# Gate computation split into halves, base products and late constants moved, in a gated-delta attention plus expert kernel

**Profiler page.** One profiled execution on the slowest core, in us unless ns is written; L12 is line 12 of the kernel. 1 busy time (PEld: TensorE's weight loads), 2 busy tenths in 40 slices (PEclk: granted clock), 3 DMA queues, 4 the chain that ended last, 5 costly groups with the idle time before them and its releaser, 6 DMA issues.

```text
span 325.5 us, 8062 instructions
## 1 busy us (share of the span) xinstructions
PE 257.5 (79%) x2167; PEld 216.4 (66%) x2168; DVE 248.1 (76%) x979; ACT 209.4 (64%) x729; POOL 156.1 (48%) x234
## 2 busy tenths in 40 slices
PE   0868297599666768999999988476899999999960
PEld 0325276477555557899989888341499999989950
DVE  3899997468899962379999999966178777777860
ACT  2086674399799942558897686563477777677720
POOL 6065562487486010033476766787034444444450
PEclk9965659599999967999999999857899999999995
DMA  7720000000000250000012722143323233333200
GB/s 199 193 83 1 0 2 0 0 3 1 0 0 4 62 198 2 2 0 3 19 52 70 275 81 69 41 141 111 85 76 99 83 95 90 99 85 90 81 30 0
DMA packets 20211, 20.57 MB, mean 63 GB/s; under 512 B 7616, under 2 KB 18116, under 8 KB 19920
## 3 DMA queue, kind: packets, MB, share of 16 engines
q1 hardware_dynamic: 17392, 13.78, 15.3%
q0 software_dynamic: 2784, 6.37, 5.5%
HBM read 12.56 MB, written 8.01 MB: 63 GB/s over the span
## 4 chain that ended last, share of the span: by engine, by line
PE 43%; DVE 27%; ACT 14%; issue 7%; DMA 3%; POOL 1%; SPq 1%; ACTq 1%; DVEq 0%
PE bank L1648 11%; PE bank L1658 10%; DVE h_all L886 5%; PE bank L1430 2%; ACT kd_all L710 2%; ACT wkbe_all L708 2%; ACT vb_all L717 2%; DMA x_all<-x 2%; PE bank L1526 2%; PE bank L1365 2%; PE bank L1533 2%; DVE ring L1085 2%; DVE h_all L894 1%; DVE h_all L891 1%; DVE st L871 1%
## 5 line engine op out<-in xcount | busy, mean ns | idle before, releaser
L606 POOL DMA_INDIRECT out<-h_all,vb_all x39 | 38.2, 978 | 52.7 <-DVE h_all L1304 51.2
L1658 PE MATMUL bank<-m_all,h_all 128*128 x312 | 42.3, 278 | 2.6 <-ACT h_all L837 1.2
L1648 PE MATMUL bank<-vb_all,rk_all 128*128 128x128 f32 x312 | 43.3, 282 | 0.0
L1283 DVE TENSOR_SCALAR h_all<-bank,b_sb 128x128 f32<-128x128 f32 x78 | 23.9, 347 | 24.5 <-PE bank L1648 18.0
L1658 PEld LDWEIGHTS bank<-m_all,h_all 128*128 128x128 f32 x312 | 37.9, 191 | 4.7 <-issue 4.6
L1648 PEld LDWEIGHTS bank<-vb_all,rk_all 128*128 128x128 f32 x312 | 37.8, 191 | 0.1
L589 POOL DMA_INDIRECT bucket<-work,slot_i x32 | 32.0, 1001 | 8.0 <-issue 7.7
L1365 PE MATMUL bank<-ones_bf,ident_bf 128*128 128x512 bf16 x93 | 32.0, 493 | 4.6 <-DVE h_all L894 2.3
L580 POOL TENSOR_TENSOR ring<-ring,mods 128x256 f32<-128x256 f32 x16 | 11.6, 726 | 43.7 <-DVE ring L1085 43.7
L830 ACT ACTIVATE vb_all<-bank,ln_b_sb,ln_g_sb 128x128 f32<-128x128 f32 x39 | 17.9, 459 | 20.5 <-PE bank L1640 18.1
L826 ACT ACTIVATE rk_all<-rkT_all 128x512 f32 x39 | 24.5, 633 | 6.7 <-issue 6.3
(11 more groups left out here) (253 smaller groups left out, 821.2 us busy)
## 6 DMA issues: line engine op xcount, KB each, us to landing
vb_all<-bucket SPq DMA_DIRECT2D x39, 130.0 KB, 2.1
x_all<-x SPq DMA_DIRECT2D x8, 256.0 KB, 5.4
rkT_all<-w_t SPq DMA_DIRECT2D x1, 2048.0 KB, 7.6
m_all<-w_t SPq DMA_DIRECT2D x1, 2048.0 KB, 8.5
bucket<-blank SPq DMA_DIRECT2D x1, 1040.0 KB, 5.7
out<-h_all,vb_all POOLq DMA_INDIRECT x39, 2.3
bucket<-work,slot_i POOLq DMA_INDIRECT x32, 2.8
h_all<-b SPq DMA_DIRECT2D x1, 512.0 KB, 4.3
```

Source lines behind the costliest of these rows:

```text
L606: pool.indirect_dma_start(out=out_rows, out_offset=bass.IndirectOffsetOnAxis(ap=tile_rows[u][:, COL_ID:COL_ID + 1].bitcast(U32), axis=0), ...
L1283: ins = dve.tensor_scalar(hidT[u % 2][:, c * P:(c + 1) * P], bank[2 + u % 2][:, c * P:(c + 1) * P], b1_sb[:, c:][:, bass.ds(e // P, 1)], 0 ...
L1648: ins = pe.matmul(bank[2 + 2 * half + u % 2][:, at * P:(at + 1) * P], w1_tile[:, u % 4, c * P:(c + 1) * P], zT[u % 2], start=True, stop=True)
L1658: ins = pe.matmul(bank[6 + u % 2][:, 0:D], hidT[u % 2][:, c * P:(c + 1) * P], w2_rows[:, c * D:][:, bass.ds(e, D)], start=(c == 0), stop=( ...
```

**Starting point.**

| quantity | value |
|---|---|
| median of 3 runs | 326.97 us (326.44 to 327.51) |
| profiled execution, own time | 327.68 us |
| span of its profile | 325.5 us |
| mean granted TensorE clock | 0.89 of full |
| busy PE / PE weight load / DVE / ACT / POOL | 257.5 / 216.4 / 248.1 / 209.4 / 156.1 us |

**Computes.**

```python
# x (2, 2048, 128); D = 128, one head, 8 experts of width 512
mod = (silu(c) @ wmod).reshape(2, 6, 1, 128)
sa, ca, ga, sb, cb, gb = (mod[:, i] for i in range(6))
ga = (2 * (ga >= 0) - 1) * maximum(abs(ga), 0.25)
gb = (2 * (gb >= 0) - 1) * maximum(abs(gb), 0.25)
h = layernorm(x) * (1 + ca) + sa
x = x + ga * attention(h)
h = layernorm(x) * (1 + cb) + sb
x = x + gb * experts(h)

# attention(h): per token
v = h @ W_write.T; gate = sigmoid(h @ W_gate.T); beta = sigmoid(h @ W_beta.T)
decay = -exp(A_log) * softplus(h @ W_alpha.T + dt_bias)
rk = h / norm(h); wk = rk shifted by one token
dec = cumsum(decay within a chunk)
M = strict_lower((beta * wk) @ wk.T * exp(dec_i - dec_j))
A = inverse(eye + M); v = A @ (beta * v); wcd = A @ (beta * wk * exp(dec))
# recurrence over the chunks
v_new = v - wcd @ S
o = (rk * exp(dec)) @ S + lower(rk @ wk.T * exp(dec_i - dec_j)) @ v_new
S = S * exp(dec_last) + (wk * exp(dec_last - dec)).T @ v_new
result = h + (o * gate) @ W_out.T

# experts(h): each token goes to the expert of its largest affinity to 8 centroids
e = argmax(h @ centroids.T); alpha = sigmoid(aff[e])
out = h + alpha * (relu(layernorm_e(h) @ w1[e].T + b1[e]) @ w2[e].T + b2[e])
```

**Patch.**

- The gates and decays are computed in two halves of 16 tiles, with logits, decay sums and decay rows in separate PSUM banks. The first half is computed behind the last h (before the last two copies of transposed rk on VectorE); the second half's steps stand in the first rounds of the m loop.
- GpSimd's base products wait until a later piece of h has been normalised (`s_n1`).
- Reading the upper modulation rows moves between the second and third piece of h. The clearing of the elimination's right side moves to GpSimd. The bound on the sixth modulation row, its difference and the routing constants move behind the third 64-wide join copy; the scaled output weights move ahead of the first.
- The idle products of the front and those of the last four steps of the pipelined recurrence are gone.
- The first four row starts of the expert loads are read into registers ahead of the wait for the last scatters, and the first `up` product is issued before the second transposed tile.

```diff
@@ -339,6 +340,18 @@
...
+        def half_tiles(h):
+            return slice(h * (NT // 2), (h + 1) * (NT // 2))
+        def logit_bank(h):
+            return bank[2 + 4 * h]
+        def decay_sums(h, which):
+            return bank[5 - 2 * h][:, which * NT:which * NT + NT // 2]
+        def dec_rows(h):
+            return bank[7 - 5 * h][0:3 * Q, 0:P]
         def rkT_bank(g):
@@ -437,17 +450,24 @@
...
+            def first_row(k):
+                return sp.value_load(sched_i[0:1, bass.ds(k, 1)], min_val=0, max_val=E * REGION)
+            def load_from(r, u):
+                sp.dma_start(tile_rows[u], bucket[bass.ds(r, P), :]).then_inc(s_load[u], 16)
+            def load(k, u):
+                load_from(first_row(k), u)
             sp.wait_ge(s_blank, 32)
             sp.wait_ge(s_rows, 1)
-            for r in range(RING):
-                n_sc = len(range(r, NCH, RING)) * B
-                sp.wait_ge(s_sc[r], 16 * n_sc)
-            def load(k, u):
-                r = sp.value_load(sched_i[0:1, bass.ds(k, 1)], min_val=0, max_val=E * REGION)
-                sp.dma_start(tile_rows[u], bucket[bass.ds(r, P), :]).then_inc(s_load[u], 16)
-            for u in range(UNROLL):
+            firsts = [first_row(u) for u in range(4)]
+            for n in range(NCH - RING, NCH):
+                sp.wait_ge(s_sc[n % RING], 16 * B * (n // RING + 1))
+            for u in range(4):
+                load_from(firsts[u], u)
+            for u in range(4, UNROLL):
                 load(u, u)
@@ -520,16 +540,17 @@
...
                 pool.wait_ge(s_h, g + 1)
+                pool.wait_ge(s_n1, min(g // 2 + 2, 4))
...
-            pool.wait_ge(s_tok, 1)
             pool.wait_ge(s_rk, NG)
...
             for n in range(NCH):
+                pool.wait_ge(s_tok, 1 + n // (NCH // 2))
                 ts = slice(2 * n, 2 * n + 2)
@@ -543,6 +564,11 @@
...
             pool.wait_ge(s_rke, NCH)
+            pool.wait_ge(s_mod, 2)
+            pool.memset(x_blk, 0.0).then_inc(s_xclear, 1)
+            pool.wait_ge(s_xclear, 1)
+            pool.memset(work[:, 1024:2048][:, 0:1024:Q + 1], 1.0).then_inc(s_xclear, 1)
+            pool.wait_ge(s_xclear, 2)
             diagonal_blocks(0, range(0, 4))
@@ -660,8 +686,31 @@
...
             rstd1(1)
+            def gate_exps(h):
+                hs = half_tiles(h)
+                act.wait_ge(s_gz, h + 1)
+                act.activation(tok[:, 9:11, hs], tok[:, 9:11, hs], ACT.Exp, scale=-1.0)
+                link(act.activation(g_t0[:, hs], g_t0[:, hs], ACT.Exp, scale=-1.0))
+                act.activation(g_t0[:, hs], g_t0[:, hs], ACT.Ln, bias=one_t[:]).then_inc(s_ge, 1)
+            def decay_exps(h):
+                hs = half_tiles(h)
+                act.wait_ge(s_dec, h + 1)
+                act.activation(e_dec[:, hs], dec[:, hs], ACT.Exp)
+                act.activation(gam[:, hs], dec_sum[:, hs], ACT.Exp)
+                act.activation(d_dec[:, hs], g_t1[:, hs], ACT.Exp).then_inc(s_dece, 1)
+            def dec_t_copy(h):
+                act.wait_ge(s_dtp, h + 1)
+                act.activation(dec_t[h][:], dec_rows(h), ACT.Copy).then_inc(s_dt, 1)
             for i in range(4):
+                if i == 2:
+                    act.wait_ge(s_w, 16 * N_SMALL)
+                    act.activation(neg_a[:], alog[:], ACT.Exp).then_inc(s_nega, 1)
                 squares(i)
+                if i == 3:
+                    gate_exps(0)
                 if i >= 2:
@@ -669,20 +718,9 @@
...
                     rkT_copy(i)
-            act.wait_ge(s_w, 16 * N_SMALL)
-            act.activation(neg_a[:], alog[:], ACT.Exp).then_inc(s_nega, 1)
-            act.wait_ge(s_const, N_CONST)
-            act.wait_ge(s_gz, 1)
-            act.activation(tok[:, 9:11, :], tok[:, 9:11, :], ACT.Exp, scale=-1.0)
-            link(act.activation(g_t0, g_t0, ACT.Exp, scale=-1.0))
-            act.activation(g_t0, g_t0, ACT.Ln, bias=one_t[:]).then_inc(s_ge, 1)
-            act.wait_ge(s_dec, 1)
-            act.activation(e_dec, dec, ACT.Exp)
-            act.activation(gam, dec_sum, ACT.Exp)
-            act.activation(d_dec, g_t1, ACT.Exp).then_inc(s_dece, 1)
-            act.wait_ge(s_dtp, 1)
-            act.activation(dec_t[:], bank[4][0:3 * Q, 0:P], ACT.Copy).then_inc(s_dt, 1)
+            decay_exps(0)
+            dec_t_copy(0)
+            gate_exps(1)
@@ -696,8 +734,12 @@
...
                 ins.then_inc(s_l, 1)
-            act.wait_ge(s_tok, 1)
+                if n == 2:
+                    decay_exps(1)
+                if n == 4:
+                    dec_t_copy(1)
+            act.wait_ge(s_tok, 2)
             for n in range(NCH):
@@ -885,18 +927,24 @@
...
                                                 ALU.subtract, ALU.mult)
-                    normed.append(done(ins))
+                    if g == groups[0]:
+                        normed.append(done(ins))
+                    else:
+                        ins.then_inc(s_n1, 1)
                 for j in range(2):
-                    after(normed[j])
+                    if j == 0:
+                        after(normed[j])
+                    else:
+                        dve.wait_ge(s_n1, i + 1)
                     scaled.append(done(dve.tensor_tensor(hv[j], hv[j], mod[1], ALU.mult)))
...
-            def bounded(m):
+            def bounded(m, scratch):
                 g = mods[:, m, :, :].rearrange("p b d -> p (b d)")
-                mag, sgn = g_mag[:, 0:B * D], g_sgn[:, 0:B * D]
+                mag, sgn = scratch[:, 0:B * D], scratch[:, B * D:2 * B * D]
                 dve.tensor_scalar(sgn, g, 0.0, 2.0, ALU.is_ge, ALU.mult)
@@ -919,12 +967,9 @@
...
             h_of(0)
-            bounded(2).then_inc(s_ga, 1)
+            bounded(2, work[:, 2048:3072]).then_inc(s_ga, 1)
             ln1_stats(2)
             h_of(1)
-            ln1_stats(3)
-            h_of(2)
-            h_of(3)
             dve.wait_ge(s_mod, 2)
@@ -932,57 +977,69 @@
...
             rows_there = done(ins)
-            dve.wait_ge(s_ga, 1)
             after(rows_there)
-            link(bounded(5))
-            dve.tensor_tensor(gb_diff[:], mods[:, 5, 1, :], mods[:, 5, 0, :], ALU.subtract)
+            dve.memset(dec3[:], 0.0).then_inc(s_hi, 1)
+            def gate_logits(h):
+                hs = half_tiles(h)
+                dve.wait_ge(s_logit, (h + 1) * NG // 2)
+                link(dve.tensor_tensor(z3[:, :, hs], logit_bank(h)[:, 0:3 * NT // 2].rearrange("p (t k) -> p k t", k=3),
+                                       nrm[:, hs].unsqueeze(1).to_broadcast([P, 3, NT // 2]), ALU.mult))
+                link(dve.tensor_scalar(z_alpha[:, hs], z_alpha[:, hs], dtb[:], None, ALU.add))
+                dve.scalar_tensor_tensor(g_t0[:, hs], z_alpha[:, hs], -1.0, z_alpha[:, hs], ALU.mult,
+                                         ALU.max).then_inc(s_gz, 1)
+                link(dve.tensor_scalar(g_t1[:, hs], z_alpha[:, hs], 0.0, None, ALU.max))
+            def decays(h):
+                hs = half_tiles(h)
+                dve.wait_ge(s_ge, h + 1)
+                link(dve.tensor_tensor(g_t1[:, hs], g_t1[:, hs], g_t0[:, hs], ALU.add))
+                dve.tensor_scalar(decay[:, hs], g_t1[:, hs], neg_a[:], None, ALU.mult).then_inc(s_decay, 1)
+                link(dve.tensor_scalar(tok[:, 9:11, hs], tok[:, 9:11, hs], 1.0, None, ALU.add))
+                link(dve.reciprocal(tok[:, 0:2, hs], tok[:, 9:11, hs]))
+                dve.tensor_tensor(beta_n[:, hs], beta[:, hs], nrm[:, hs], ALU.mult)
+            def sums(h):
+                hs = half_tiles(h)
+                dve.wait_ge(s_decp, h + 1)
+                dve.tensor_copy(dec[:, hs], decay_sums(h, 0))
+                dve.tensor_scalar(neg_dec[:, hs], decay_sums(h, 0), -1.0, None, ALU.mult)
+                link(dve.tensor_copy(dec_sum[:, hs], decay_sums(h, 1)))
+                dve.tensor_tensor(g_t1[:, hs], dec_sum[:, hs], dec[:, hs], ALU.subtract).then_inc(s_dec, 1)
+            def split(h):
+                hs = half_tiles(h)
+                link(dve.tensor_copy(dec3[:, 0, hs], dec[:, hs]))
+                link(dve.tensor_tensor(dec_res[:, 0, hs], dec[:, hs], dec3[:, 0, hs], ALU.subtract))
+                link(dve.tensor_copy(dec3[:, 1, hs], dec_res[:, 0, hs]))
+                link(dve.tensor_tensor(dec_res[:, 1, hs], dec_res[:, 0, hs], dec3[:, 1, hs], ALU.subtract))
+                dve.tensor_copy(dec3[:, 2, hs], dec_res[:, 1, hs]).then_inc(s_dec3, 1)
+            def token_scalars(h):
+                hs = half_tiles(h)
+                dve.wait_ge(s_dece, h + 1)
+                dve.tensor_tensor(beta_e[:, hs], beta[:, hs], e_dec[:, hs], ALU.mult).then_inc(s_tok, 1)
+            ln1_stats(3)
+            h_of(2)
+            h_of(3)
+            gate_logits(0)
+            dve.wait_ge(s_nega, 1)
+            dve.tensor_scalar(neg_a[:], neg_a[:], -1.0, None, ALU.mult).then_inc(s_nega, 1)
+            dve.wait_ge(s_nega, 2)
+            decays(0)
```

(89 more changed lines are left out.)

**Predicted.** The vector engine was taken to bound the kernel up to 63 us. Front -4.3, joins +1.3, drain -0.3 and first loads with swapped products -1.0 summed to -4.3 us, say 322.6 us, range 317.8 to 326.0.

**Outcome.** Slower: a run takes 1.2% more time than it did.

The changed kernel takes 331.10 us (median; 328.82 to 333.43) against 326.97 us before: a ratio of 1.0124 (95% interval 1.0076 to 1.0173). It is slower by 1.2%. Its four executions fall into two pairs, 328.82 and 328.93 us against 333.27 and 333.43 us, where those of the kernel before lay 1.1 us apart. The profiled execution took 333.27 us, with a span of 331.2 us at a mean granted clock of 0.84 (before: 325.5 us at 0.89). It is one of the slower pair, so the profile shows 5.7 us more of span where the medians differ by 4.1 us; the faster pair was not profiled.

A forecast was written before the change was run, and what follows sets the result against it.

The forecast's parts named there:

- the sum: Whole kernel: front -4.3, joins +1.3, drain -0.3, first row load and swapped products -1.0, together -4.3 us.
- 1.4 us of slower logits: Front: without idle products the logits may run at the lower clock, 3.6 us instead of 2.2.
- strongest case against: Front, loop, drain: clock stays 0.5, m rounds 1.6 not 1.16 us, second half and late bound delay; 328.5 us; slower: 0.06.
- The last h at about 41 us: Front: holding base products back frees the second and third quarter, moving the last h from 45.6 to about 41 us.
- The m loop begins at 56.5 us: End of front: halving takes the gates off the chain behind h, so the loop begins 5.6 us earlier.
- 1.3 us back inside the loop: First m rounds: second half's gates, 3.4 us, against vector gaps of 0.5 to 0.8 us a round, lose 1.3 us.
- Late constants, 1.3 us: Joins: scaling output weights adds 0.4 us; late gate bound and difference, about 2 us, start at 125.9; together +1.3 us.
- Drain, -0.3 us: Drain: gpsimd issues scatters back to back, 1.27 us apart, so dropping idle products gives only about 0.3 us.
- First loads and swapped products, -1.0 us: After the last landing: reading registers earlier and swapping first products give about 1 us; first row load started 1.2 us behind.

**Why the prediction was wrong.**

The prediction was 322.6 us, 1.3% faster; the kernel became 1.2% slower, at 331.1 us. The main cause is the removal of the 44 idle products of the front, for which the sum held nothing but 1.4 us of slower logits. With them put back and all the rest of the change kept, the kernel took 328.03 us, 1.0006 (0.9980 to 1.0033) of the kernel before, instead of 1.0124: about 3.9 us of the 8.4 us between prediction and result. Taken out of the kernel before alone, they cost 0.68% (0.36 to 1.01%), with a stall of 1.3 us in the joins there too. Their worth hangs on the rest of the schedule: where GpSimd's base products were not held back, the kernel took 1.0103 with the idle products and 1.0112 without. The other 4.5 us are the gains of the sum, which were used up elsewhere (below).

The removal costs in two ways in the changed kernel.

- **An instruction fetch behind a large load, about 0.6%.** The prediction did not consider it at all. With fewer TensorE instructions, the point at which its next 16 KB of instructions is fetched fell where SyncE had just started the 2 MB load of w1 (issued at 113.0 us). The fetch moved at 118.8 us, behind most of the load, and TensorE stood still for 1.5 us in the midst of the joins, which then took 11.75 instead of 9.4 us, at a mean clock of 0.53 (119 to 130 us) for 0.66 before (117 to 127 us). With the load issued behind the joins, and TensorE's program the same, that fetch went at 114.5 us, the joins took 9.84 us and the kernel 1.0059 of before. With 44 products of 8 columns in place of the idle ones (same number of instructions, hardly any work) the joins took 9.43 us and the kernel 1.0066 of before. As the interval of the changed kernel (1.0076 to 1.0173) overlaps theirs, the 0.6% is a rough size. Which executions are hit is partly chance: a kernel with the same TensorE program did not stall in its profile, as its fetch went at 113.05 us, just ahead of the load at 113.19 us. The two executions of the changed kernel at 328.9 us may be ones without the stall; they were not profiled.
- **TensorE's clock from the front into the loop, the rest.** The prediction saw that logits may take 3.6 instead of 2.2 us (3.58 measured) and named slower rounds as its strongest case against. But it gave them the chance of an outlier, though the clock was 0.5 to 0.8 in the front even with the idle products. Without them it was 0.50 from 14 to 63 us and 0.51 from 63 to 72 us (before: 0.66 from 14 to 54 us, 0.60 from 54 to 63 us and 0.84 from 63 to 72 us), and the rounds took 1.7 us each up to 72 us. The size of this part, 0.6%, is what is left when the stall is gone: both kernels without the stall and without idle products (1.0066 and 1.0059) lie above the one with idle products (1.0006). No trace shows all of it in one place: the profiled execution with the load issued late, close to its median, began its joins only 0.4 us later than the one with idle products, and the recurrence 0.8 us later.

The terms of the sum that were meant to pay, read from the profiles:

- **The last h at about 41 us** (from 45.6 us): it ended at 43.3 us. The hold frees the second quarter fully, as said. It does not free the third: that took 3.10 us with the hold and without, for 4.18 us before. The fourth took 6.14 us, as before; GpSimd could not start its products during VectorE's scaling and began them just at the fourth normalisation. So the last h came 2.3 us later than predicted.
- **The m loop begins at 56.5 us**: it began at 59.3 us, and at 58.8 us with the idle products back. The first half's gates ran beside GpSimd's products, at 1.0 to 1.3 us for operations of 0.23 us, and the last copies of transposed rk waited behind them on VectorE. Without the hold the last h came 2 us later and the loop began at the same time. So the hold bought nothing at the start of the loop.
- **1.3 us back inside the loop**: with the idle products put back, first decay rows to last M took 24.5 us against 21.0 us: 3.5 us back, all that the earlier start had won. About 2.7 us of it are the second half's gates and the rest a lower clock (0.84 for 0.91): an execution with the 44 products of 8 columns, at a clock of 0.92, took 23.7 us. The failed step was to set the second half's operations against VectorE's gaps. TensorE runs the rounds in program order: it waited 0.3 us for the decays, spent 0.9 us on their sums, and waited 1.2 us for the split ahead of the decay rows at 68.1 us, so that every later round moved.
- **Late constants, 1.3 us**: 0.9 us. From the first product of the recurrence to the first state product it took 2.16 instead of 1.27 us; scaling the output weights cost nothing.
- **Drain, -0.3 us**: 0.0. GpSimd's last twelve scatters, with the last h2 between them, start within 15.78 us before (210.26 to 226.04 us) and within 15.75 us after (215.52 to 231.27 us). That GpSimd bounds the drain was right.
- **First loads and swapped products, -1.0 us**: +0.7 us. The first load came 0.7 us sooner behind the last scatter (3.12 for 3.85 us), but TensorE was still in its idle products until about 237.4 us, part of them at the lower clock, so the first transposed tile was 0.1 us sooner. And the swap put the second transpose behind the first `up` product: the second tile was transposed 1.99 us behind the first instead of 1.00 us, and the first second-layer product came 4.20 us behind the first tile instead of 3.41 us. Issuing the first product sooner cost 0.8 us.

So, idle products of the front aside, the change gave about what it took: nothing in the front and loop together (the joins began at 116.7 us in both), 0.9 us more for the late constants, 0.8 us more for the swap, 0.5 us less between the last scatter and the first transposed tile, two stretches 0.3 us shorter each, and so 0.7 us more span (326.2 for 325.5 us). These are readings of one profile each; no run took the late constants, the swap, the second half's gates or the dropped idle products of the recurrence alone.

What stays open: what sets the clock in the first rounds of the loop. It rose from 0.5 to full at 66.0 us in the kernel before, at 66.5 us with the idle products back and at 72.0 us with them but without the hold; without idle products it rose at 63.7 us (44 products of 8 columns), 67.9 us (kernel before without them), 68.2 us (load issued late), 71.8 us (changed kernel) and 72.1 us (changed kernel without the hold). Idle products thus do not fix that moment, and no run tells why the kernel with them but without the hold was 1% slower than that with both.

**What to carry to other kernels.**

Products that nobody reads are part of the schedule: before they are removed, price the stretch behind them at the lower clock, row by row, and take that as the likely case. Test them together with what else moves ahead of them: here they were worth 1.2% with GpSimd's products held back and nothing without. A change in the number of instructions of an engine moves its later instruction fetches; look in the trace for waits on "issue" beside a large load, and keep large loads away from stretches where an engine with a long program is critical. Work put into the gaps of one engine has to be followed through every in-order engine that waits for it.

**What the runs showed of the hardware.**

- A fetch of 16 KB of instructions took about 1 us in itself, but behind 1.70 MB of a 2 MB load it went at 118.8 us, where it went at 114.5 us without the load, and TensorE stopped for 1.5 us (1.3 us in the kernel before without its idle products). The Trainium skill (Runtime: NRT & Kernel Launch, section "Instruction fetch mechanics") says that instructions come in blocks of 16 KiB over a DMA queue, at a cost that is mostly hidden. The size agrees with the traces (the page of before has 16 transfers with 0.26 MB); the cost did not stay hidden for the one that fell behind the load.
- GpSimd and VectorE hold each other up in both directions: a 1.27 us product of GpSimd took 3.38 us behind VectorE's products, and VectorE operations on 16 columns took 1.0 to 1.3 us, where one of them took 0.23 us with GpSimd at rest.
- The granted clock rose from 0.5 to full between 63.7 and 72.1 us in kernels whose loop began between 58.8 and 63.8 us, and did so with idle products ahead of the loop (66.0, 66.5 and 72.0 us) as without.
